# Macaron block with routed experts: attention sums as diagonal matmuls, reciprocal through Ln and Exp with one Newton step, row arithmetic in groups

### Which function is being tuned?

```python
x = x + 0.5 * ffn(layernorm(x))        # ffn(z) = z + expert(rms_norm(z)), expert chosen by nearest centroid of 8
x = x + attn(layernorm(x))
x = x + 0.5 * ffn(layernorm(x))

# attn, z of 512 tokens x 128:
r, k, v = split(z @ W_rkv + b_rkv)
r = sigmoid(r); k = exp(k); kv = k * v
u1, u2 = scan(lam, kv), scan(lam, k)   # y[t] = lam * y[t-1] + u[t], along the tokens
x = (u1 + gamma * kv) / (u2 + gamma * k + 1e-06) * r
out = x @ W_o + b_o

# expert e, z of tokens x 128:
a, g = split(z @ up_w[e])              # 256 + 256
y = (a * silu(g)) @ down_w[e]
```

### Which lines change?

- **Attention sums on PE.** `diag_lam` and `diag_gam` are diagonal matrices. `den_sum` and `num_sum` form gamma * u[t] + lam * y[t-1] with two fp32 matmuls each on 512 columns, in place of POOL's and ACT's sums (gamma now holds one more). The matrix `wo_neg` carries a sign. `att_start` adds x1 with an identity matmul, so that ACT's `x2_copy` takes x2 out of PSUM, in place of L1192.
- **Reciprocal.** `reciprocal_seed` (ACT: Ln, then Exp of the negative) in the iteration of the denominator; in the next one `gate` (DVE, three operations on 512 columns) makes a Newton step and multiplies by the numerator.
- **x1 from the first expert stage.** Rows stored to `xn_scratch` carry their own scale and shift (130 columns); `base_rows` runs in stage 0 for all 39 tiles, `y_sum` adds, `y_moments` takes the statistics into six more columns, and `gather_y` brings finished rows of 134 columns. L586 and L1137 are gone. Normalised rows lie in `rows_mem`, so the masks of `route` wait for their stores (new wait ahead of L973). POOL's gathers wait for `base_rows` too, with six buffers, and the store ring has four places.
- **Row arithmetic in groups on DVE.** `x1_args`/`x1_rows` for batches 0, 1, 2, 3 alone, then 4 and 5, 6 and 7 together; `x2_args`/`x2_rows`/`x2_residual` for two batches at a time.
- **POOL** keeps transfers only in this stage: all gathers, then all scatters. The loop has 11 iterations. The third block's scores all lie in one PSUM bank, and banks are given out anew.

The core of the diff ("..." is left out):

```diff
+X1_GROUPS = ((0, 1), (1, 2), (2, 3), (3, 4), (4, 6), (6, 8))
+                sp.wait_ge(ab_ready, 2 * (b // ROW_BATCHES + 1))
...
-                sp.dma_start(xn_tiles[:, here, :], xn[:, here, :]).then_inc(xn_stored, 16)
+                sp.dma_start(xn_tiles[:, here, :], rows_out[:, here, 0:XN_W]).then_inc(xn_stored, 16)
...
-            def denominator(b):
-            def gated(b):
...
                     pool.wait_ge(xt_transposed, j - GATHER_BUFS + 1)
+                    pool.wait_ge(base2_ready, j - GATHER_BUFS + 1)
                 gather_x(j)
...
+            gather_tiles(0, B * BT)
+            pool.wait_ge(tokens_filled, 2)
+            for b in range(GROUPS2[-2][0]):
+                scatter_rows(b)
+            for b in range(GROUPS2[-2][0], B):
                 scatter_rows(b)
...
+            def reciprocal_seed(b):
+                act.wait_ge(den_ready, b + 1)
                 if b >= 2:
                     act.wait_ge(gate_ready, b - 1)
+                step.after(step.mark(nc.scalar.activation(recip[:, b % 2, :], den_r[:, b % 2, :], ACT.Ln)))
+                nc.scalar.activation(recip[:, b % 2, :], recip[:, b % 2, :], ACT.Exp, scale=-1.0).then_inc(recip_ready, 1)
...
+            for i in range(B + 3):
                 if 1 <= i <= B:
                     keys(i - 1)
+                if i <= 4:
+                    seed_x1(i)
                 if i < B:
+                    normalise(i)
                 if 1 <= i <= B:
+                    one_more(i - 1)
+                if i < B:
+                    xa_copy(i)
+                if i in (5, 7, 9):
+                    seed_x2((i - 5) // 2)
+                if i == 5:
+                    seed_x1(5)
+                if 6 <= i:
+                    normalise_ffn(i - 6)
+                if i == B + 2:
+                    normalise_ffn(i - 5)
+                if 3 <= i:
+                    x2_copy(i - 3)
+                if 2 <= i < B + 2:
+                    reciprocal_seed(i - 2)
+                if 3 <= i:
                     transposed_copy(1, i - 3)
+            seed_x2(n_groups - 1)
+            for b in range(*GROUPS2[-1]):
+                normalise_ffn(b)
...
+                dve.wait_ge(xn_stored, 16 * B)
                 v.tensor_tensor(in_tile[:, :, :], iota_tile[:, :, :], hi[:, :].unsqueeze(1).to_broadcast(all_tiles),
...
                     if j < SLOT_TILES:
                         hidden(j)
+                    if j >= DOWN_LAG:
+                        y_sum(j - DOWN_LAG)
                     if j + 2 < SLOT_TILES:
                         x_lo(j + 2)
-                    if j >= DOWN_LAG:
-                        y_copy(j - DOWN_LAG)
+                    if f == 0 and j >= DOWN_LAG:
+                        y_moments(j - DOWN_LAG)
...
+            def denominator(b):
+                dve.wait_ge(den_done, b + 1)
+                dve.wait_ge(ex_ready, b + 1)
...
+                v.scalar_tensor_tensor(den_r[:, b % 2, :], den_ps[:, :], DEN_EPS, ex_r1[:, b % 2, :], ALU.add, ALU.mult
+                                       ).then_inc(den_ready, 1)
+            def gate(b):
+                dve.wait_ge(recip_ready, b + 1)
+                part = step.mark(v.scalar_tensor_tensor(den_r[:, b % 2, :], den_r[:, b % 2, :], LARGEST, recip[:, b % 2, :],
+                                                        ALU.min, ALU.mult))
+                dve.wait_ge(num_done, b + 1)
...
+                v.tensor_tensor(quot[:, :], num_ps[:, :], recip[:, b % 2, :], ALU.mult).then_inc(quot_ready, 1)
+                step.after(part)
+                dve.wait_ge(quot_ready, b + 1)
...
+                v.scalar_tensor_tensor(gate_t[:, b % 2, :], den_r[:, b % 2, :], 2.0, quot[:, :], ALU.subtract, ALU.mult
+                                       ).then_inc(gate_ready, 1)
...
+            x1_args(0)
+            x1_rows(0)
+            for i in range(1, B + 3):
+                if i == 1:
+                    x1_args(1)
+                    x1_rows(1)
+                if i == 3:
+                    x1_args(3)
+                if 2 <= i < B + 2:
+                    scan_k(i - 2)
+                if i == 3:
+                    x1_rows(3)
+                if 2 <= i < B + 2:
+                    product(i - 2)
+                if i in (5, 7, 9):
+                    x2_args((i - 5) // 2)
+                if 3 <= i:
+                    gate(i - 3)
+                if i == 2:
+                    x1_args(2)
+                if 2 <= i < B + 2:
+                    scan_kv(i - 2)
+                    denominator(i - 2)
+                if i == 2:
+                    x1_rows(2)
                 if i in (6, 8, 10):
                     place((i - 6) // 2)
                 if i == 10:
                     list_tiles(False)
+                if i == 4:
+                    x1_args(4)
+                    x1_rows(4)
                 if i == 5:
+                    x1_args(5)
+                    x1_rows(5)
+                if i in (5, 7, 9):
+                    x2_rows((i - 5) // 2)
+                    choose(1, i - 5, i - 3)
+                    x2_residual((i - 5) // 2)
+                if 3 <= i:
+                    measure(i - 3)
+            x2_args(n_groups - 1)
+            x2_rows(n_groups - 1)
+            choose(1, *GROUPS2[-1])
+            x2_residual(n_groups - 1)
             experts(1)
...
+            def project_v(b):
+                if b >= 1:
+                    pe.wait_ge(kv_ready, b)
+                mm(v_ps[:, :], wrkv[:, 2 * P:3 * P], xa_t[:, b % 2, :], start=True, stop=True).then_inc(v_done, 1)
+            def den_sum(b):
+                pe.wait_ge(u_k_ready, b + 1)
...
+                mm(den_ps[:, :], diag_gam[:, :], ex_k[:, b % 2, :], start=True, stop=False)
+                mm(den_ps[:, 1:L], diag_lam[:, :], u_k[:, b % 2, 0:L - 1], start=False, stop=True).then_inc(den_done, 1)
...
+                mm(att_ps[:, :], ident[:, :], x1[:, BT * b:BT * (b + 1), 0:D], start=False, stop=False)
...
+            for i in range(B + 3):
+                if 3 <= i:
+                    att_start(i - 3)
+                if 2 <= i < B + 2:
+                    den_sum(i - 2)
                 if i < B:
                     xa_transpose(i)
+                if 1 <= i <= B:
+                    project_v(i - 1)
+                if i in (5, 7, 9):
+                    score_batch(1, i - 5)
+                    score_batch(1, i - 4)
+                if i < B:
+                    project_kr(i)
+                if 3 <= i:
+                    att_out(i - 3)
+                if 2 <= i < B + 2:
+                    num_sum(i - 2)
+                if 3 <= i:
                     xn_transpose(1, i - 3)
+                if i in (5, 7, 9):
+                    ranks2((i - 5) // 2)
+            for b in range(*GROUPS2[-1]):
+                score_batch(1, b)
             experts(1)
```

549 lines of the change are left out of this document (260 added, 289 removed).

### What did one profiled run look like?

One profiled execution on the slowest core, in us unless ns is written; L12 is line 12 of the kernel. 1 busy time (PEld: TensorE's weight loads), 2 busy tenths in 40 slices (PEclk: granted clock), 3 DMA queues, 4 the chain that ended last, 5 costly groups with the idle time before them and its releaser, 6 DMA issues.

```text
span 321.0 us, 5601 instructions
## 1 busy us (share of the span) xinstructions
PE 233.4 (73%) x1266; PEld 182.6 (57%) x1269; DVE 240.2 (75%) x755; ACT 185.5 (58%) x490; POOL 199.8 (62%) x211
## 2 busy tenths in 40 slices
PE   3992179999999435663947647495546789999991
PEld 3992156899999312232634324455335379999981
DVE  4976855666666436999999999899998766666661
ACT  2479207888886305353363726546214768888880
POOL 7440037766661177877768446677887677676676
PEclk9999999999999859758678596776555799999998
DMA  7896002333334221111010000101013354441100
GB/s 199 250 317 195 0 16 51 84 97 95 95 71 67 75 57 49 27 33 32 1 34 16 18 0 1 37 1 37 9 46 102 105 158 138 126 122 41 46 29 13
DMA packets 27880, 23.20 MB, mean 72 GB/s; under 512 B 4538, under 2 KB 24137, under 8 KB 27848
## 3 DMA queue, kind: packets, MB, share of 16 engines
q1 hardware_dynamic: 23304, 13.71, 15.3%
q0 software_dynamic: 4544, 9.12, 10.6%
HBM read 13.04 MB, written 10.23 MB: 73 GB/s over the span
## 4 chain that ended last, share of the span: by engine, by line
PE 39%; DVE 30%; issue 13%; POOL 10%; ACT 5%; DMA 3%; POOLq 0%; ACTq 0%; DVEq 0%
PE y_ps L1339 7%; POOL out L504 5%; DVE down_raw L1208 4%; PE up_ps L1312 4%; PE up_ps L1314 4%; PE up_ps L1313 4%; PE ht_ps L1328 4%; DVE rows_stats L772 3%; POOL x_xn L496 3%; PE up_ps L1394 3%; PE tr L1243 2%; PE y_ps L1257 2%; PE tr L1303 2%; PE up_ps L1257 2%; DVE x_xn L1192 2%
## 5 line engine op out<-in xcount | busy, mean ns | idle before, releaser
L480 POOL DMA_INDIRECT gathered<-xn_scratch,src_tok x39 | 37.0, 949 | 39.1 <-DVE src_tok L994 22.8
L1012 DVE TENSOR_TENSOR hid<-up_ps,silu 128x256 f32<-128x256 f32 x78 | 33.1, 424 | 31.8 <-ACT silu L626 31.8
L1339 PEld LDWEIGHTS y_ps<-down_half,ht 128*128 128x128 f32 x312 | 45.9, 190 | 7.5 <-issue 1.6
L1339 PE MATMUL y_ps<-down_half,ht 128*128 x312 | 47.8, 275 | 0.2
L496 POOL DMA_INDIRECT x_xn<-y_scratch,pos_i x32 | 32.9, 1028 | 21.3 <-DMA y_scratch<-y_out 12.5
L504 POOL DMA_INDIRECT out<-rows_mem,x_xn x36 | 35.4, 983 | 15.7 <-issue 13.4
L609 ACT ACTIVATE rows_log<-rows_arg 128x12 f32<-128x12 f32 x12 | 2.5, 212 | 66.1 <-DVE rows_arg L802 66.1
L618 ACT ACTIVATE xt_hi<-tr,cols 128x128 fp32r<-128x128 f32 x78 | 28.6, 368 | 20.6 <-PE tr L1303 20.4
L1312 PE MATMUL up_ps<-up_hi,xt_hi 128*128 x78 | 37.6, 482 | 2.9 <-DVE xt_lo L1003 2.9
L491 POOL DMA_INDIRECT slot_scratch<-rows_mem,pos x32 | 32.7, 1021 | 10.7 <-issue 8.6
L1003 DVE SCALAR_TENSOR_TENSOR xt_lo<-tr,cols,xt_hi 128x128 fp32r<-128x128 f32 x78 | 27.2, 350 | 13.3 <-ACT xt_hi L618 6.2
(11 more groups left out here) (224 smaller groups left out, 603.7 us busy)
## 6 DMA issues: line engine op xcount, KB each, us to landing
x_xn<-slot_scratch SPq DMA_DIRECT2D x39, 72.0 KB, 1.9
y_scratch<-y_out SPq DMA_DIRECT2D x13, 192.0 KB
x_xn<-in_L_attn_inputs SPq DMA_DIRECT2D x8, 256.0 KB, 4.8
up_raw<-in_L_ffn_up_w SPq DMA_DIRECT2D x1, 2048.0 KB, 9.5
xn_scratch<-x_xn SPq DMA_DIRECT2D x8, 256.0 KB, 3.6
slot_scratch<-empty_row SPq DMA_DIRECT2D x9, 72.0 KB, 3.1
gathered<-xn_scratch,src_tok POOLq DMA_INDIRECT x39, 2.6
out<-rows_mem,x_xn POOLq DMA_INDIRECT x36
```

The source lines that it names most:

```text
L480: pool.indirect_dma_start(gathered[:, j % GATHER_BUFS, :], None, xn_dram, bass.IndirectOffsetOnAxis(ap=src_tok[:, j:j + 1], axis=0)).then_ ...
L1012: v.tensor_tensor(hid[:, n % HID_BUFS, :], up_ps[n % 2][:, 0:HID], silu[:, n % 2, :], ALU.mult).then_inc(hid_ready, 1)
L1339: last = mm(y_ps[n % 2][:, 0:D], ht[:, n % HT_BUFS, c * P:(c + 1) * P], down_half[:, at], start=c == 0, stop=c == 1)
```

### How fast was the old version?

| | us |
|---|---|
| median of 3 runs (lowest, highest) | 323.76 (323.48, 324.5) |
| the profiled execution | 322.73 |
| its span, first to last instruction | 321.0 |
| PE busy | 233.4 |
| DVE busy | 240.2 |
| ACT busy | 185.5 |
| POOL busy | 199.8 |
| first expert stage, about | 51 to 108 |
| attention stage, about | 111 to 251 |
| second expert stage, about | 252 to 318 |

### Did it help?

The kernel now needs 3.3% less time.

The changed kernel takes 313.11 us (median of 4 runs, 311.25 to 313.74) beside 323.62 for the kernel before (4 runs, 322.58 to 324.5): ratio 0.967, 95% interval 0.961 to 0.972. On a second chip it took 312.87 us, ratio 0.966 (0.963 to 0.968); that run, called c0_after, is the control of the experiments. The profiled execution took 311.25 us with a span of 309.5, and 314.25 with 312.5 for the control.

What follows compares the result with a forecast made beforehand. VectorE was taken to bound the attention stage, TensorE the expert stages. A walk gain of 17.3 less 6.6 for clock falls gave 10.7, called 10.5 us, from a median of 323.76 to 313.3; range 305.0 to 322.5.

Steps and rivals of the forecast that it cites:

- the hole: Attention stage, ahead of batch 4: ScalarE's seed waits for VectorE arguments; 15.7 us from batch 3, TensorE idle some 5.5.
- The walk: Attention stage, 11 iterations followed by the last resource: last activation ends at 233.8, against 251.14 before, 17.3 us earlier.
- the loop now closes over ScalarE: Attention stage, batch 4 to 5: transposes, projections, exponentials and normalising on ScalarE set the pace, 10.4 us.
- The clock: Attention stage: TensorE falls to half clock ahead of batches 1, 2 and 4; 2.4, 1.7 and 2.5 us charged, 6.6 together.
- The first expert stage: 39 statistics added to VectorE, about 80% busy, TensorE still at 100%: taken as 0 (0 to 8 us).
- the third rival: First expert stage slows by VectorE's new order and POOL's wait for base activation: 0.2 us a tile, about 321; chance 0.08.
- The term for the front: Front, ahead of the first expert stage: two more small first-row operations in each of two groups, 0.3 us (0 to 0.8).
- The gathers of wider rows: Gathers after the first expert stage: rows grow from 512 to 536 bytes, taken as 0 (minus 0.3 to plus 1).
- The second expert stage: Stage after attention: keeps its work, so a change of 0 us.
- The first (full clock throughout): TensorE stays at full clock in the attention stage, the 6.6 us is not paid: about 306.7 us; chance 0.16.
- The second did not: Clock falls in every attention iteration, 11 x 2.5 = 27.5 us against 17.3 gained: 10.2 slower, 334; chance 0.13.
- The fourth did not: Attention stage: POOL with transfers only still stalls VectorE's small operations, 5 us lost, 318 us; chance 0.08.

Runs made afterwards that it cites:

- e4_fill: The changed kernel with 12, 10 and 18 extra bf16 matmuls on TensorE in its gaps ahead of batches 1, 2 and 4; 308.3 us.
- e8_act: The changed kernel with three more 512-column activations on ScalarE ahead of the normalising ones in iterations 2 to 10; 317.71 us.
- e7_pe: The changed kernel with the denominator's sum on TensorE made twice in each of iterations 2 to 9; 322.87 us.
- e1_bufs10: The changed kernel with ten gather buffers in place of six; 308.16 us.
- e3_hole: The changed kernel with first-row arguments of batches 4 and 5 moved ahead of iteration 3's residual statistics, their second half behind iteration 4's product; 306.12 us.
- e10_best: The changed kernel with ten gather buffers, 576-byte rows, earlier arguments of batches 4 and 5, fills at batches 1 and 2, more warming matmuls; 298.87 us.
- e6_pool: The changed kernel with 20 additions of two 512-column operands on POOL behind its gathers of attention rows, results never read; 316.94 us.

### Why was the prediction right?

The time, 313.11 us, is the 313.3 that was predicted, and the mechanism in the attention stage is the one predicted: the pace passes from VectorE to a loop in which TensorE is full. That the total fits to 0.2 us is luck, since pieces that were off by +6 and -7 met; the working was less good than the sum.

- **What bounds the kernel, and the hole.** Right. The reciprocal is gone from VectorE, the row operations take 0.17 us, TensorE is full at clock 1.00 in the steady loop. The hole ahead of batch 4 was predicted as 15.7 us with TensorE idle for some 5.5; it is 15.03 with 5.29.
- **The walk.** T(3) to T(4), T(5) to T(6) and T(6) to T(7) came out at 15.03, 11.77 and 9.67 us for 15.7, 12.0 and 10.4. With the falls taken away (e4_fill) T(1) to T(2) and T(2) to T(3) fit within 0.1. The sums of unit durations were 0.2 to 0.7 too long there, although they held nothing for handoffs, and 2.7 from T(7) on. Of these, 2.4 lie between the value projection of batch 7 (the next matmul starts at 212.98) and the last gate (225.88), 12.9 us for 15.3: the walk put the scores of iteration 9 ahead of VectorE's chain, which in the trace overlaps with them. From the first gather to T(0) it was 0.8 too short, since the warming matmuls were not in it. The step "the loop now closes over ScalarE" holds by e8_act, but by e7_pe TensorE's own work is a second loop of nearly the same length, which the walk did not have at T(5) to T(7).
- **The clock.** Place and number of the falls were right, the price was not: 2.2 us each were charged (6.6 for three), 1.4, 1.6 and 1.2 measured. Single charges were 2.4, 1.7 and 2.5. That the work at half clock is paid was right: of 1.6, 1.7 and 1.4 us lost, nearly all is. The term that was mis-sized is the length of a fall, "some 5 us" from one row of the kernel before; here it was some 3 us. In e1_bufs10 and e3_hole one fall each lasts 6 us and costs 2.9 and 2.8, so the 2.5 was not out of reach.
- **The first expert stage.** Here the step failed: 0 (0 to 8) was taken with the argument that VectorE has room. VectorE was not the matter. The new wait of POOL's gathers for ScalarE's base activation, with six buffers, took their reserve away, and 3.2 us were lost from the third tile to the last; without the wait nothing is lost there. The wait was named in the third rival, but priced as a loss on every tile; it came as single late landings at an unchanged pitch of 1.47. One sign of being wrong did come: on the mean the tiles are 1.53 us apart, 1.44 before. The term for the front, 0.3, came out as nothing: the first tile starts at 47.37, and at 47.35 before.
- **The gathers of wider rows.** Taken as 0 (minus 0.3 to plus 1); from the last statistics' end (112.29) to the first gather 3.10 us pass, where 2.33 passed before from the last output operation's end (108.57). This time goes with the landing of the last output stores: with 576-byte rows the way from the last tile to the first gather is 1.0 shorter than in the control.
- **The second expert stage.** Taken as 0. From the table load to the first output matmul of that stage it was 9.92 us before (251.14 to 261.06) and 11.67 after (238.09 to 249.76). Five of the experiments' kernels show 9.9 there, among them e1_bufs10, e3_hole and e4_fill, six others 11.1 to 12.1. Every trace but that of e10_best, which has more warming work, shows a fall of the clock about there. It costs nothing where the clock is at 1.00 while TensorE is full with the first tiles, and 1.2 to 2.2 us where it is at half there; the same stretch, from 8 to 10 us behind the table load, in the control and in e1_bufs10 (TensorE's busy time, count, granted clock, DMA share, GB/s):

```profile
249.12:251.12 2.00, 2.00 (x8) 0.50 0.65 195
```

```profile
244.79:246.79 2.00, 2.00 (x12) 1.00 0.61 169
```

  The edits of e1_bufs10, e3_hole, e4_fill and e6_pool do not touch this stage, so some 1.7 us of the gains in the traces of the first three hang on when the clock is at half and not on what was edited. What sets that is left open.
- **The rivals.** The first (full clock throughout) did not come: three falls stayed. The second did not: from 172 to 232 us the granted clock is 1.00. Its premise was also a little off: of the eight batches before, T(0) and T(1) have their transposes at full clock (0.66 us). The Trainium skill ("TensorE: Matmul & The Clock Gate", section "HAM oscillation — how this bites in real kernels") describes a loop whose wait in each round makes every round start slow; this trace does not show it in the steady loop, where the waits had gone. The third came in part, by another mechanism, and was hidden in the total by the clock's overcharge and by sums of the walk that were too long. The fourth did not: beside POOL's transfers VectorE's row operations keep 0.17, and e6_pool shows what 20 additions on POOL would have cost.

### What carries over to other kernels?

When a consumer is added to a ring of buffers, count the reserve of the producer again: an issue pitch equal to the pitch of use leaves none, and each late landing then shows on the busiest engine. When work is moved to the idle engine until the loop is balanced, price a clock fall by the time at half clock that traces show, with its spread (3 us in most falls here, 6 in some), and test each engine with added work, since one that is busy 77% (ScalarE, 7.7 of 10 us here) can close the loop. A blind sum that is right should still be compared piece by piece.

### What did the runs show that I had not expected?

Stores of 520-byte rows land later than stores of longer rows of 576. The page's lines of stores (KB each, median us from issue to landing), before, control, 576 bytes:

```profile
xn_scratch<-x_xn SPq DMA_DIRECT2D x8, 256.0 KB, 3.6
```

```profile
xn_scratch<-rows_mem SPq DMA_DIRECT2D x8, 260.0 KB, 6.3
```

```profile
xn_scratch<-rows_mem SPq DMA_DIRECT2D x8, 288.0 KB, 4.6
```

The 520-byte store lands 2.7 us later than one of 512 bytes, for 2% more data; over all traces with 520 bytes the median is 6.0 to 7.6 us, with 576 it is 4.3 and 4.6. For POOL's transfers the traces show no such difference: their share of the DMA engines' time is 10.6% before (9.12 MB), 11.8 to 13.7% with 520 and 536 bytes (9.26 MB), and 12.5 and 12.8% with 576 (9.70 MB). How much of the stores' delay is the length of a row and how much its start was not tried.
